# Unread TensorE products ahead of the wide score units of a causal attention solve

## The edit

A bfloat16 tile of zeros, `awake`, is filled once. After `free(t)` and ahead of its scores, each measure unit issues `3 * W // SEQ` matmuls of 512 columns with that tile as weights and as moving data, into the two banks of its own room. Nothing reads them; the unit's scores overwrite them with `start=True`. By the widths this is 0, 0, 1, 1, 1, 2, 2, 3 products in each unit of blocks 0 to 7, which have 8, 8, 16, 16, 32, 32, 32, 32 units: 288 products in each half, 576 in all. The order of the units is kept.

```diff
+        awake = sb("awake", [P, 512], BF16)
...
+                dve.memset(awake[:], 0.0).then_inc(m["const_ready"], 1)
...
                     free(t)
+                    keep_awake(t, 3 * W // SEQ)
                     for k in range(heads_at_once(p)):
...
+                def keep_awake(t, n):
+
+                    for k in range(n):
+                        pe.matmul(room(t)[:, 512 * (k % 2):512 * (k % 2) + 512], awake[:, 0:P], awake[:],
+                                  start=True, stop=True)
...
-                pe.wait_ge(m["const_ready"], 4)
+                pe.wait_ge(m["const_ready"], 5)
```

## What the kernel has to compute

```python
# x is (4, 1024, 256); 16 heads of 16
q, k, v = ...                                   # rotary projection
logits = einsum('bhqd,bhkd->bhqk', q, k) * scale
probs = softmax(logits + causal_mask)
L = eye(s) - tril(probs, -1)
rhs = diagonal(probs)[..., None] * v
A = solve_triangular(L, rhs, lower=True)        # s = 1024 rows, one system per head
x = x + layernorm(A_joined @ Wd.T + bd)
```

## The kernel as it stood

| what | before |
|---|---|
| median of 3 runs | 2719.51 us (2711.32 to 2722.03) |
| profiled execution, its own time | 2721.11 us, span 2719.3 us |
| TensorE matmul busy | 2134.6 us (78%), 20792 instructions |
| VectorE, ScalarE, GpSimd busy | 1413.2, 1017.1, 861.3 us |
| granted TensorE clock, mean | 0.799 of full speed |
| scores of the maxima (L1387) | 302.3 us in 768 matmuls, mean 493 ns |
| maxima (L1189) | 346.1 us in 352 reductions |

### One profiled run, no edit

One profiled execution on the slowest core, in us unless ns is written; L12 is line 12 of the kernel. 1 busy time (PEld: TensorE's weight loads), 2 busy tenths in 40 slices (PEclk: granted clock), 3 DMA queues, 4 the chain that ended last, 5 costly groups with the idle time before them and its releaser, 6 DMA issues. The chain is left out here.

```text
span 2719.3 us, 51138 instructions
## 1 busy us (share of the span) xinstructions
PE 2134.6 (78%) x20792; PEld 1389.7 (51%) x20792; DVE 1413.2 (52%) x2978; ACT 1017.1 (37%) x1954; POOL 861.3 (32%) x1440
## 2 busy tenths in 40 slices
PE   6998789995644367887875467788887699999996
PEld 4666545553423245554544344554466466666664
DVE  5777633324545376667642476666744433333332
ACT  2222111111212446667754456667762122222220
POOL 2444401113322455434431556434432200000000
PEclk9999989997877555666776556666777799999998
DMA  2000010002276200010136110000002200000001
GB/s 85 2 1 1 1 35 0 0 0 105 68 111 104 20 14 14 14 14 2 14 50 69 14 14 14 14 14 2 2 3 69 74 0 1 0 0 0 0 0 62
DMA packets 92505, 68.59 MB, mean 25 GB/s; under 512 B 56483, under 2 KB 83619, under 8 KB 92163
## 3 DMA queue, kind: packets, MB, share of 16 engines
q1 hardware_dynamic: 88736, 59.08, 11.0%
q10 hardware_dynamic: 3555, 6.49, 1.7%
HBM read 43.99 MB, written 20.97 MB: 24 GB/s over the span
## 5 line engine op out<-in xcount | busy, mean ns | idle before, releaser
L1318 ACT ACTIVATE att_ps_s<-att_ps_s,att_neg_max 128x256 f32<-128x256 f32 (+7 forms) x512 | 365.8, 720 | 251.1 <-DVE att_neg_max L1189 250.6
L1387 PE MATMUL att_ps_s<-k_all,att_q_blk 96*128 96x512 bf16 (+3 forms) x768 | 302.3, 493 | 109.2 <-ACT att_ps_s L1318 86.2
L1189 DVE TENSOR_REDUCE att_neg_max<-att_ps_s 128x1 f32<-128x640 f32 (+7 forms) x352 | 346.1, 1026 | 60.0 <-PE att_ps_s L1390 57.5
L1175 POOL TENSOR_TENSOR att_outer<-att_leaf,att_inverse 128x31 f32<-128x31 f32 (+15 forms) x496 | 252.5, 509 | 280.0 <-DVE att_leaf L1226 242.3
L1179 POOL TENSOR_TENSOR att_inverse<-att_inverse,att_outer 128x31 f32<-128x31 f32 (+15 forms) x496 | 268.2, 541 | 38.9
L1841 PE MATMUL moe_ps_y<-moe_w,moe_hT 128*128 128x256 f32 x1152 | 262.1, 381 | 3.1 <-DVE moe_hT L1728 3.1
L1739 DVE SCALAR_TENSOR_TENSOR moe_acc<-moe_ps_y,moe_comb,moe_acc 128x256 f32<-128x256 f32 x256 | 106.2, 477 | 288.4 <-PE moe_ps_y L1841 288.4
L1841 PEld LDWEIGHTS moe_ps_y<-moe_w,moe_hT 128*128 128x128 f32 x1152 | 219.3, 191 | 64.7 <-issue 32.5
L1825 PE MATMUL moe_ps_h<-moe_xT,moe_w 128*128 128x512 f32 x512 | 233.0, 598 | 0.0
L1343 ACT ACTIVATE att_probs<-att_ps_s 128x1024 f32<-128x1024 f32 x168 | 170.9, 1026 | 147.0 <-PE att_ps_p L1428 86.8
L1415 PE MATMUL att_ps_s<-att_q_blk,k_all 99*128 99x128 bf16 x1792 | 176.5, 263 | 36.8 <-issue 11.9
(11 more groups left out here) (216 smaller groups left out, 3604.1 us busy)
## 6 DMA issues: line engine op xcount, KB each, us to landing
qk_parts<-rot_stage SPq DMA_DIRECT2D x8, 1536.0 KB, 5.9
att_q_blk<-qk_parts SPq DMA_DIRECT2D x192, 64.0 KB, 4.0
k_all<-qk_parts ACTq DMA_DIRECT2D x24, 256.0 KB, 22.6
k_all<-qk_parts SPq DMA_DIRECT2D x24, 256.0 KB, 11.4
x_rest<-x_sb SPq DMA_DIRECT2D x1, 4096.0 KB, 18.5
x_sb<-x_rest SPq DMA_DIRECT2D x8, 512.0 KB, 4.5
moe_w<-in_L_ffn_w SPq DMA_DIRECT2D x16, 256.0 KB, 5.0
out_x<-x_sb SPq DMA_DIRECT2D x4, 1024.0 KB, 8.4
```

Of the source, the lines that this page charges most:

```text
L1175: pool.tensor_tensor(t, leaf[:, k + 1:LEAF, k].unsqueeze(2).broadcast_to([P, below, w]), inverse[:, k, 0:w].unsqueeze(1).broadcast_to([P, ...
L1189: dve.tensor_reduce(neg_max[:, t.p % 2, t.a:t.a + n], room(t).rearrange("p (n w) -> p n w", n=n)[:, :, 0:W], AX, ALU.max, negate=True).the ...
L1318: last = act.activation(out, out, ACT.Exp, bias=neg_max[:, t.p % 2, h:h + 1], accum_out=total[:, t.p % 2, h:h + 1])
L1387: mm = pe.matmul(out[:, c:c + w], q_blk[0:KROWS, p % 3, h, :], k_all[0:KROWS, h, c:c + w], start=True, stop=not own)
```

## Timing with the edit

Change in run time: +0.29%.

The changed kernel took 2725.85 us (median of 20 runs, 2718.22 to 2733.08) against 2718.68 us (20 runs): ratio 1.0029, 95% interval 1.0018 to 1.0040, so 7 us slower. TensorE's mean granted clock rose from 0.799 to 0.863 all the same. The profiled execution is 2721.3 us long.

The account below looks back on a forecast made before the run. VectorE was taken to set the pace in the wide maxima, the ring of three rooms close behind. About 50 us won over twelve wide blocks, less about 20 us given back, made 30 us: 2690 us, range 2635 to 2760 us.

Parts of the forecast that it names:

- about 50 us won at the higher clock: Twelve wide blocks, each gaining 4 to 5 us on work done at half clock between and after the maxima units.
- 20 us given back: Loss from units that already ran at full clock and narrower units whose one product doesn't lift the clock: about 20 us.
- the clock: In block 7's maxima, the products leave TensorE no idle time and so bring its clock from 0.50 to 1.00.
- the strongest counter-case: Clock stays low: block 7's 64 units take 1.14 us more each, some 130 us in all, 2850 us; slower by over 0.5%: 0.23.
- most of the 124 us lies in time that VectorE sets: The 576 products' TensorE time at full clock, 124 us, falls mostly within VectorE's pace; the maxima hardly get shorter.
- 1.18 us of products and scores: TensorE's time at full clock for three products plus scores in a block 7 unit, set against 1.22 us of a maximum.
- ring of rooms: In the wide maxima, the ring of three rooms was put close behind VectorE, which sets the pace; no size given.
- 4 to 5 us for each wide block: Estimated gain out of some 46 us at half clock: solve steps among the maxima, the shift, first past scores behind.
- the forecast gain: 30 us in sum over the whole kernel, from solve steps, shift and first past scores running at the higher clock.

## Review

### Why the prediction was wrong

I predicted 2690 us, 30 us faster, from about 50 us won at the higher clock and 20 us given back; the kernel became 7.2 us slower (2725.85 against 2718.68 us, ratio 1.0029). The time lies inside the wide range of 2635 to 2760 us, but on the other side.

**The main cause.** The unread products stand between the moment a room of PSUM comes free and the scores that VectorE waits for. That makes each trip round the room's loop longer than the clock they bring makes it shorter. In block 7 a unit stays on TensorE for 1.30 us at full clock with three products, against 1.13 us at half clock without; the round of three rooms takes 3.87 us for 3.70, and the block's maxima, from the first to the last, 45.3 us for 43.8. With products of 32 columns the stay was 1.22 us and the round 3.78 us. Blocks 5 and 7 lost 5.6 us in this way, in both halves together, and every other profile with these products in that place shows it again (45.2 to 45.3 us in block 7, 38.4 to 39.7 us in block 5, where it had been 37.3). Two changes each remove the loss, by the medians: the same columns moved out of the loop, into a spare half bank ahead of the wait, gave 2720.08 us (1.0003), and the same instructions with 32 columns gave 2716.58 us (0.9989). Without the products of block 7 alone it was 2721.17 us (1.0014).

**Right: the clock.** The products keep it at 1.00 of 2.4 GHz through the maxima of blocks 5 to 7, where it had been 0.50 (1.2 GHz) for most of the time, and the slower kernel I named as the strongest counter-case, with the clock staying low (2850 us), didn't come. In blocks 2 to 4, with one product in a unit, the mean clock reached 0.59 to 0.93 and the maxima took 2.4 us more in all. The Trainium skill, in "TensorE: Matmul & The Clock Gate", Part 1, says that this clock gate takes only these two levels; the windows that lie inside one level agree (0.50 and 1.00).

**Wrong: "most of the 124 us lies in time that VectorE sets".** I set 1.18 us of products and scores (my own rows add up to 0.60 + 3 x 0.215 = 1.25 us) beside 1.22 us of a maximum and took them for parallel. They are parallel only as engines: a unit passes TensorE, VectorE and ScalarE one after the other and holds its room all the while. With three rooms the sum of the stays (1.13, 1.16 and 1.20 us, and some 0.2 us of handing over), not three times the longest, set the 3.70 us. I had named the ring of rooms as "close behind" VectorE and left it out of the sum. Counting columns would have given the sign where the clock comes up fully: in the rows I had, 1024 columns take 0.43 us more at half clock than at full, which is about what 1024 columns take at 2.4 GHz, so by this estimate products pay for themselves in the loop only while they have fewer columns than the scores and the bias beside them. Block 7 has 1536 against 1024 + 128 and lost 1.5 us a half, block 5 1024 against 768 + 128 and lost 1.2 us, block 6 1024 against 896 + 128 and stayed the same (40.2 to 40.3 us). Block 4, 512 against 640 + 128, changed by 0.7 us one way in one half and 0.9 us the other way in the other.

**Wrong: 4 to 5 us for each wide block from the work at half clock between and behind the maxima.** The steps of the solve set among the maxima did run at full clock in blocks 5 to 7, and these stretches got no shorter for it. The leads (from the transposition of the shift of the block before to a block's first maximum, blocks 2 to 7 of both halves) took 373.7 us in sum before and 373.9 us after. TensorE still idles in the wait for the shift, and behind it the past scores begin at 0.50 as before. The clock that the products keep up is lost before it reaches the work it was meant for. What the leads then take depends on when the clock comes back or falls again. Block 6's lead fell from 44.5 to 40.1 us with the change, but in the kernel without block 7's products it was 39.9 us in one half and 44.1 us in the other, with the same instructions in both.

**One explanation that fell, and one not tested.** Time won ahead of VectorE's leaf transpositions (7.9 us a block, which prepare the solve) seemed to turn into a longer wait behind them: in block 7 it grew from 0.8 to 3.1 us. But with these transpositions cut to a quarter, which leaves the solve incomplete, the change still cost 7.7 us (2632.21 to 2639.90 us). Whether the forecast gain would come if the clock stayed up behind the maxima is not shown: 20 more products in each wait for the shift held it only until just behind that wait, and left the time at 2723.67 us, with 379.1 us in all between shift and maxima.

**What stays open.** That the products' columns in that place cost the time is shown by the two changes that remove the loss; how the 7.2 us are made up is not. The profiled executions of the two kernels differ by 2.0 us: the maxima of blocks 2 to 7 took 8.0 us more, the leads 0.2 us more, the first block of the second half 9.3 us less for a reason that no run shows, and the part behind the last shift 3.7 us more. With the transpositions cut, the maxima grew by only 3.1 us and the leads by 9.9 us. And with products of 32 columns, the profiled execution, the longest of twelve, had nearly the maxima of the change (490.3 us in all for 492.4), though its median was 9 us lower. With the products moved out of the loop the maxima took 11.0 us less than before, and yet the kernel was no faster, since the leads were 21 us longer in its profile. A wait that this experiment needed is a part of it. Why the clock then came back only some 15 us into block 7's leads, with TensorE at work without a gap in its records for the last 13 of them, no run here separates.

### What to carry to other kernels

Work that only keeps TensorE's clock up must stand where nobody waits behind it: not between the wait for a buffer and the result that the next engine needs. If several engines pass a few buffers round, compare the sum of their stays with the number of buffers times the slowest engine's pace, and count the added columns against those they speed up. Ask then which work runs at the higher clock, and whether an idle wait lies between it and the place where the clock is held.

### What the runs showed of the hardware

In the kernel before, TensorE's records cover 3.7 us of each 4 us in block 7's maxima, and the clock stays at 0.50 from about 1335 to 1382 us; a busy share read from records doesn't tell that the clock will rise. Idle time of some 1.4 us, in pieces of 0.95 and 0.53 us between the same instructions, was followed by a fall of the clock in one half of the solve and not in the other, and the lead it lies in took 44.1 us for 39.9. Cutting VectorE's leaf transpositions to a quarter saved 86 us (2718.0 to 2632.2 us), about as much as it took off VectorE's own busy time: 122.7 us before, and 64 x 0.607 = 38.8 us with the cut, 83.9 us less. With VectorE busy for only 52% of the span, I hadn't expected all of that time to count.
